# Second attention: for units 1, 4, 7, 10 and 13 of every sixteen, VectorE subtracts the row maxima and ScalarE takes one exponential over 512 columns

**Trace summary.** How to read it: one execution, slowest core, us unless ns; L and a number is a source line. 1 busy time by engine, 2 the same in 40 slices (tenths; PEclk the granted TensorE clock), 3 DMA queues, 4 the chain that set the end, 5 groups by cost and what they waited for, 6 DMA issues and landing times. The chain is left out here.

```text
span 1589.4 us, 25228 instructions
## 1 busy us (share of the span) xinstructions
PE 1474.0 (93%) x7436; PEld 1222.1 (77%) x7436; DVE 1169.9 (74%) x2086; ACT 835.8 (53%) x1944; POOL 437.4 (28%) x413
## 2 busy tenths in 40 slices
PE   4879999999999999999999986999988999699999
PEld 3668887878888888878888875887866888477777
DVE  7588888788887988987888886222555886878843
ACT  5276476575665664764755753322225897133221
POOL 4323333333143143323332210000024554133300
PEclk9889999999999999999999998999989999899999
DMA  5411210301212112103102004210003432133201
GB/s 169 165 45 47 89 58 20 112 33 40 92 53 68 51 46 86 53 26 106 40 24 96 14 8 126 66 58 1 0 27 98 102 96 55 50 110 99 65 14 40
DMA packets 71888, 101.13 MB, mean 64 GB/s; under 512 B 13568, under 2 KB 39552, under 8 KB 71808
## 3 DMA queue, kind: packets, MB, share of 16 engines
q1 hardware_dynamic: 63200, 83.16, 17.3%
q0 software_dynamic: 2560, 8.39, 1.8%
q10 hardware_dynamic: 6080, 8.98, 1.5%
HBM read 84.58 MB, written 13.83 MB: 62 GB/s over the span
## 5 line engine op out<-in xcount | busy, mean ns | idle before, releaser
L204 DVE SCALAR_TENSOR_TENSOR ncode<-nsign,ncode 128x512 f32<-128x512 bf16 (+1 forms) x462 | 378.4, 819 | 54.8 <-ACT nsign L682 23.1
L682 ACT ACTIVATE nsign<-nnorm 128x512 bf16<-128x512 f32 x480 | 284.4, 626 | 68.7 <-DVE ncode L204 60.9
L1679 PE MATMUL pj<-xT_hi,wT_hi 128*128 128x512 f32 x352 | 141.8, 403 | 15.6 <-DVE wT_lo L1583 7.9
L622 POOL CAST qk_hi<-raw_qk 128x512 fp32r<-128x512 f32 x62 | 43.7, 705 | 368.7 <-PE pj L867 354.1
L1681 PE MATMUL pj<-xT_hi,wT_lo 128*128 128x512 f32 x352 | 138.1, 392 | 0.0
L1680 PE MATMUL pj<-xT_lo,wT_hi 128*128 128x512 f32 x352 | 138.0, 392 | 0.0
L690 ACT ACTIVATE prob<-prob,nmax 128x128 f32<-128x128 f32 x256 | 99.2, 389 | 48.3 <-DVE nmax L793 48.3
L818 DVE SCALAR_TENSOR_TENSOR acc<-pj,tg,acc 128x512 f32<-128x512 f32 x128 | 93.4, 744 | 21.3 <-PE pj L867 21.3
L865 PE MATMUL pj<-v_hi,cT_hi 128*128 128x512 f32 x256 | 101.6, 397 | 6.7 <-ACT V L654 6.7
L865 PE MATMUL pj<-cT_hi,qk_hi 128*128 128x512 f32 x256 | 104.6, 409 | 0.3 <-ACT V L654 0.2
L865 PE MATMUL pj<-o_hi,a_hi 128*128 128x512 f32 x256 | 101.0, 395 | 4.1 <-DVE a_lo L811 4.1
(11 more groups left out here) (216 smaller groups left out, 3558.2 us busy)
## 6 DMA issues: line engine op xcount, KB each, us to landing
raw_qk<-in_wqk SPq DMA_DIRECT2D x31, 512.0 KB, 4.5
nraw<-in_nf_src POOLq DMA_DIRECT2D x32, 256.0 KB, 4.0
raw_o<-in_wo SPq DMA_DIRECT2D x32, 256.0 KB, 2.7
nf_dq<-nraw ACTq DMA_DIRECT2D x32, 256.0 KB, 2.1
raw<-nf_dq SPq DMA_DIRECT2D x32, 256.0 KB, 3.1
raw_v<-in_wv SPq DMA_DIRECT2D x28, 256.0 KB, 4.4
raw_first<-in_gq SPq DMA_DIRECT2D x18, 256.0 KB, 2.6
k1d_hi<-k_dram SPq DMA_DIRECT2D x32, 128.0 KB, 2.7
```

Source lines behind the costliest of these rows:

```text
L204: return dve.scalar_tensor_tensor(code, sign, float(NF4_CODE[k + 1]), code, op0=ALU.min, op1=ALU.max)
L622: pool.tensor_copy(dst, src).then_inc(s_whi, 1)
L682: act.activation(nsign[:, k % 4, :], nnorm[:, c % 2, :], ACT.Sign, bias=-nf4_threshold(lev)).then_inc(s_nsign, 1)
L1679: pe.matmul(bank, hi, M.xT_hi[:, k, half(j)], start=(k == 0), stop=False)
```

**Old kernel.**

| what | value |
|---|---|
| time, median of 3 runs | 1590.48 us |
| the profiled execution, its own time | 1591.25 us |
| span of its profile | 1589.4 us |
| exponentials of the second attention, first to last start | 1211.9 to 1338.1 us |
| busy from 1260 to 1276 us: TensorE, VectorE, ScalarE, GpSimd | 16.00, 13.05, 13.99, 8.63 us |
| granted TensorE clock from 1260 to 1276 us | 1.00 |

**Task.**

```python
def _L1_xattn_ref(query, key, value, Wq, Wk, Wv, Wo):
    ...
    scores = jnp.einsum('bhqd,bhkd->bhqk', q, k) * scale
    probs = jax.nn.softmax(scores, axis=-1)
    out = jnp.einsum('bhqk,bhkd->bhqd', probs, v)
    out = out.transpose(0, 2, 1, 3).reshape(b, sq, DIM)
    return out @ Wo
...
x = x + jnp.tanh(g_xattn[1]) * _L1_xattn_ref(_layernorm(x, axis=-1), ctx_4096, ctx_4096, ...)
```

**Patch.** For five units of sixteen VectorE adds the negated maxima to the scores, out of the bank into the probability buffer, right after it took the maxima and ahead of the sums of the unit before. ScalarE then takes one exponential over all 512 columns of that buffer, in place, instead of four over 128 columns. The other eleven units are as they were.

```diff
+    SHIFTED = tuple(range(1, UNITS, 3))
+    shifted = lambda g, n: nth(len(SHIFTED), g, SHIFTED.index(n))
...
                     act.wait_ge(s_nmax, nth(UNITS, g, n))
                     act.wait_ge(s_pT, nth(UNITS, g, n - 4))
-                    for a in range(REP1):
-                        last = act.activation(prob[:, n % 4, tile(a)], M.pj[n % 4][:, tile(a)], ACT.Exp,
-                                              bias=nmax[:, n % 4, a:a + 1])
-                    last.then_inc(s_exp, 1)
+                    if n in SHIFTED:
+                        act.wait_ge(s_shifted, shifted(g, n))
+                        act.activation(prob[:, n % 4, :], prob[:, n % 4, :], ACT.Exp).then_inc(s_exp, 1)
+                    else:
+                        for a in range(REP1):
+                            last = act.activation(prob[:, n % 4, tile(a)], M.pj[n % 4][:, tile(a)], ACT.Exp,
+                                                  bias=nmax[:, n % 4, a:a + 1])
+                        last.then_inc(s_exp, 1)
...
                     dve.tensor_reduce(nmax[:, n % 4, :], scores, AX.X, ALU.max, negate=True).then_inc(s_nmax, 1)
+                    if n in SHIFTED:
+                        dve.wait_ge(s_nmax, nth(UNITS, g, n))
+                        dve.wait_ge(s_pT, nth(UNITS, g, n - 4))
+                        dve.tensor_tensor(prob[:, n % 4, :].rearrange("p (a k) -> p a k", a=REP1), scores,
+                                          nmax[:, n % 4, :].unsqueeze(2).broadcast_to([P, REP1, S]),
+                                          ALU.add).then_inc(s_shifted, 1)
                 m = n - 1
```

More of the change, by code:

```diff
@@ L986, in attention1_phase @@
     s_nmax = sem("s_a1_nmax")
+    s_shifted = sem("s_a1_shifted")
     s_exp = sem("s_a1_exp")
@@ L1115, in _ @@
         def _(dve):
-            for s, n in ((s_nmax, UNITS), (s_rec, UNITS), (s_rsum, UNITS), (s_alo, 4)):
+            for s, n in ((s_nmax, UNITS), (s_shifted, len(SHIFTED)), (s_rec, UNITS), (s_rsum, UNITS), (s_alo, 4)):
                 dve.sem_inc(s, n)
```

**Effect.** Change in run time: +0.42%.

The changed kernel takes 1597.51 us (median of 5 runs, 1597.07 to 1598.86) against 1590.48 us: 1.0042 times as long, with a 95% interval of 1.0031 to 1.0054, which is 4.9 to 8.6 us slower. The profiled execution took 1597.07 us and its span is 1595.2 us, 5.8 us more than before. In the changed file the lines of the second attention have other numbers: scores L1206 and L1207, transposes L1214, maxima L1142, the new pass L1146, the wide exponential L1100, the four narrow ones L1103, sums L1154, inverse L1157, GpSimd's multiply L1069, the low part L1163, the copy of the transposed block L1094.

A forecast was written before the change was run, and what follows sets the result against it. The prediction took TensorE to bound this stage. About 0.35 us at step 1 and 0.5 us at step 13 made 0.9 us a turn, 3.5 us over four turns: 1594.0 us from 1590.5 us, range 1590.3 to 1599.5 us.

The forecast's parts named there:

- Direction and mechanism: Second attention: VectorE's pass ahead of the sums delays GpSimd's multiply and the transposes by 0.7 us; slower by over 0.2%, chance 0.52.
- ScalarE is not what TensorE waits for: Shifted units: the wide exponential relieves ScalarE of about half a microsecond each, and nothing of that comes off the end.
- The work nearly fits by sum, its place decides, no loss in steps 4, 7 and 10: VectorE: 13.8 us added against 13.2 us idle before the maxima; in steps 4, 7, 10 TensorE is slower, delay should vanish.
- 0.5 us at step 13: Faster half of each turn, where VectorE's low part adds 0.69 us to the pass: 0.5 us more expected.
- 0.35 us at step 1: Faster half, step also carrying the low part, transposes already waiting 0.20 us: about 0.35 us more expected.
- The way to no loss, that the shorter exponential lets the sums catch up: Shifted units: exponential ready half a microsecond sooner, so TensorE still finds its operands; the time stays at 1590.5 us.
- The sum: Losses at steps 1 and 13 together: 0.9 us a turn, 3.5 us over four turns, giving 1594.0 us.

**Why the prediction was right or wrong.**

In what follows a turn is 16 units, and step n is the time from the score products of unit n to those of unit n+1; VectorE's low part is the subtraction that finishes an output in steps 1, 5, 9 and 13.

**Direction and mechanism: right.** The kernel became slower, 1597.51 against 1590.48 us, because VectorE's new pass delays the chain of sums, inverse, multiply and transposes in two places of each turn of sixteen units, and TensorE, which has no time to spare there, waits. The main cause is those two places: the passes of units 1 and 13, in steps that also carry VectorE's low part and in the half of a turn in which TensorE's steps take 1.8 us. With only these two passes, turns 1 to 3 lost 3.6 us of the 4.2 us that all five cost there; with five passes set in the other half they lost nothing. What sets those two apart is the slack of their chains before the change, 0.13 and 0.44 us between the end of GpSimd's multiply and the transposes, against 0.70 us or more for all other units. The low part, which stands on VectorE's queue ahead of the next unit's maxima and so ahead of these units' sums, is the likely reason for the small slack; that is read from the timelines, and no run moves the low part alone. With the two passes of that half moved two steps behind the low part, to units 3 and 15, turns 1 to 3 lost 0.16, 0.48 and 0.42 us. Part of this saving is not the low part's: the chains that unit 3's pass delays end in the slower half.

**ScalarE is not what TensorE waits for: right.** With the wide exponential alone, the subtraction left out, turns 1 to 3 took the same 31.27, 31.25 and 29.47 us as before, and the kernel 1.0006 times as long (0.9997 to 1.0016). The Trainium skill, Perfetto Trace Analysis, section Optimizing Scalar/DVE Operations, says that grouping into larger operations can improve throughput if the engine is saturated. The runs agree with its condition: one 594 ns pass stood for four that took 1.14 us together, and ScalarE only waited longer for the transposes.

**The work nearly fits by sum, its place decides, no loss in steps 4, 7 and 10: right, but for the first turn.** With passes on units 4, 6, 7, 8 and 10 VectorE was busy 90.56 of 98 us, more than in the changed kernel (87.38 us of 98), and TensorE lost 0.01 us a turn at most behind the first turn. The passes of units 7 and 10 cost nothing in turns 1 to 3. In the first turn VectorE also splits weights in steps 6, 8, 10 and 12, and the pass of unit 10 falls among them: step 10 grew by 0.50 and step 12 by 0.72 us.

**0.5 us at step 13: right in size, the working open.** Steps 15 and 0, in which its delay arrives, grew by 0.47 us together in turns 2 and 3 (0.07 and 0.40). The prediction took a slack of 0.70 us, read at unit 15, a pass that uses it up, and 0.69 us of low part on top; how that gives 0.5 us it does not say. The chain of unit 13 had 0.44 us of slack, and its transposes came 0.41 us later behind its scores.

**0.35 us at step 1: the term that was mis-sized.** Steps 3 and 4, in which this delay arrives, grew by 0.89 to 0.90 us together in turns 2 and 3 (0.16 and 0.73 to 0.74) and by 1.18 us in turn 1. Three things stood otherwise than the prediction had them.

- The slack was not 0.70 us. That was read at unit 15; the multiply of unit 1 ended 0.14 us ahead of its transposes. The sign of it was the wait of 0.20 us that the weight load of these transposes showed before the change. The prediction names it beside the smaller of its two figures, as if TensorE already lost it, though it gives no working. TensorE did not lose it: the transposes started 0.56 us behind the scores of that step and 0.54 to 0.57 us behind those of others, and the step took 2.10 us like its neighbours. The wait meant that the slack was used up, so nearly the whole delay had to show.
- The pass was priced at its duration, 0.69 us. At unit 1 it holds VectorE for 0.81 us: from the maxima to the sums the distance was 0.61 us before (1277.52 to 1278.13) and is 1.42 us with the pass between them (1280.82 to 1282.24). At units 4, 7, 10 and 13 the pass starts 0.69 to 0.73 us behind the maxima that it waits for, near its price; why it is 0.1 us more at unit 1 is not shown.
- A gap of 0.20 us ahead of the low part, 0.47 us in turn 1, in which VectorE waited for nothing that the profile shows. With only units 1 and 13 shifted this gap is not there, and step 4 grew by 0.62 to 0.66 us instead of 0.73 to 1.02.

Pass and gap make the delay: in turn 2 the maxima of unit 2 come 0.93 us later behind their scores than before, 0.81 us from the pass and 0.12 us from the inverse to the low part, which start 0.39 us apart (1282.95 to 1283.34) instead of 0.27 us (1278.84 to 1279.11).

**The way to no loss, that the shorter exponential lets the sums catch up: it did not happen.** With the passes kept and the four narrow exponentials put back, turns 1 to 3 lost 1.49, 1.38 and 1.31 us, against 1.47, 1.39 and 1.30 in the changed kernel. The sums of unit 1 started behind the maxima of unit 2 on VectorE's own queue, long after their exponential had ended.

**The sum.** Forecast were 0.9 us a turn, 3.5 us; the turns lost 1.28, 1.47, 1.39 and 1.30 us, 5.44 us, and the span grew by 5.8 us. That the first turn comes near the others is luck: with only units 1 and 13 shifted it lost 0.16 us, so its loss comes of the other passes and the weight splits, which the forecast left out. Another 1.2 us of the 7.03 us between the medians is not seen in the profiled pair; it lies within the interval of 4.9 to 8.6 us. With the pass moved behind the sums of the unit before, turns 1 to 3 lost 0.97, 0.74 and 0.73 us, 1.72 us less in all. That order was no remedy, as the first turn then lost 3.20 us.

**What to carry to other kernels.**

Spare time of an engine, added up over a stretch, says whether extra work fits; what it costs is settled by the slack of the chain in each step, so read that slack unit by unit, and put such work into the steps in which the bounding engine is slow and no other periodic work stands: the same five passes cost this kernel 4.2 us over three turns in one set of units and nothing in another. A short wait that already shows on the bounding engine's weight loads is a sign of spent slack, not a cost to subtract; see first whether the step there is longer than its neighbours. Price an instruction by the distance that it puts between the ones around it, in the place where it will stand: 0.81 us at unit 1 here, where its duration is 0.69 us.

**What the runs showed of the hardware.**

Ahead of the maxima of unit 0, VectorE shows a gap of 0.37 us in turn 2 and of 0.31 us in turn 3, put down to nothing that the profile shows. The program writes turn 0 out and runs turns 1 to 3 as a loop: turn 1, which is entered without a branch back, shows no such gap. In the kernel before VectorE is idle there for as long (0.36 and 0.31 us), but that is put down to the scores. In the changed kernel, where VectorE is late, the gap delays it further, though steps 1 and 2 of TensorE still took 3.59 us; with passes at units 3 and 15 those steps took 0.25 to 0.30 us more in turns 2 and 3, and 0.08 us more in turn 1. The gap of turn 2:

```profile
1278.76 0.18 DVE L1157 RECIPROCAL rsum<-rsum 128x4 f32<-128x4 f32 x1
...
1279.30 0.69 DVE L1142 TENSOR_REDUCE nmax<-pj 128x4 f32<-128x512 f32 x1 [0.37 <-issue]
```

The Trainium skill, Runtime: NRT & Kernel Launch, section Instruction fetch mechanics, says that a taken branch to a target outside the instructions at hand stalls the engine until they are fetched. That would fit a gap at the head of the loop; no run here tells it from another cost of the branch. The gap of 0.20 to 0.47 us ahead of the low part is left open as well.
